# Tiles used in place, four quantisation result buffers, moved loads, and one meeting of the engines fewer in a two-layer macaron block

**Profile.** The page is one execution under the profiler, slowest core; times in us unless marked ns, Lnnn a source line. Parts: engine busy times, 40 slices in busy tenths (PEclk is TensorE's granted clock), DMA queues, the critical chain, the costliest instruction groups (busy, mean ns, idle before and its releaser), DMA issues.

```text
span 3112.2 us, 34410 instructions; the slowest of 8 cores (3081.0 to 3112.2 us)
## 1 busy us (share of the span) xinstructions
PE 2406.0 (77%) x11482; PEld 1009.1 (32%) x11482; DVE 1571.3 (50%) x2385; ACT 1299.1 (42%) x1823; POOL 73.1 (2%) x109
## 2 busy tenths in 40 slices
PE   3888446656763888529999997878777884999998
PEld 1333112222331333214444443323222221444443
DVE  3527934145554435857557545634333112855854
ACT  2437324542211436414325313646566891432531
POOL 0000000001111000000000001000000000000000
PEclk8999777878886999869999998889899997999999
DMA  7000763766657000360101064020200205010000
GB/s 144 27 28 10 191 178 122 239 236 192 204 181 185 29 28 1 135 216 1 54 10 45 28 115 68 7 72 1 68 1 1 75 18 166 1 55 21 35 28 27
DMA packets 125773, 252.14 MB, mean 81 GB/s; under 512 B 16419, under 2 KB 39075, under 8 KB 125604
## 3 DMA queue, kind: packets, MB, share of 16 engines
q1 hardware_dynamic: 79892, 156.61, 15.8%
q0 software_dynamic: 36496, 59.78, 9.3%
q10 hardware_dynamic: 9216, 33.56, 3.3%
HBM read 221.61 MB, written 58.72 MB: 90 GB/s over the span
## 4 chain that ended last, share of the span: by engine, by line
PE 54%; DMA 15%; DVE 13%; ACT 10%; issue 7%; SPq 0%; ACTq 0%; DVEq 0%; POOLq 0%; POOL 0%
PE pbig L1852 14%; PE pb L1870 9%; PE pbig L1870 5%; ACT a1P L1602 5%; PE pb L1453 4%; PE pbig L461 3%; PE pbig L464 3%; PE pb L1544 2%; PE pb L1495 2%; DMA cn<-cn_w 2%; DMA qst<-wfcT 2%; DMA qst<-wprT 2%; DMA xs_a<-a1xr 2%; DMA a0xt<-xs_a 2%; DMA wprq_d<-qout 2%
## 5 line engine op out<-in xcount | busy, mean ns | idle before, releaser
L1852 PE MATMUL pbig<-lnx,wfcq 128*128 128x512 bf16 x2048 | 447.7, 382 | 18.5 <-DVE lnx L1966 18.5
L1602 ACT ACTIVATE a1P<-pbig,a1neg 128x1024 bf16<-128x1024 f32 (+1 forms) x320 | 309.9, 983 | 198.4 <-PE pbig L1524 194.1
L1852 PEld LDWEIGHTS pbig<-lnx,wfcq 128*128 128x128 fp8e4 x2048 | 201.1, 98 | 264.1 <-issue 25.2
L1870 PE MATMUL pb<-gs,wprq 128*128 128x512 bf16 x1280 | 280.2, 379 | 0.0
L1922 ACT ACTIVATE g<-pbig 128x512 bf16<-128x512 f32 x256 | 152.2, 597 | 150.7 <-PE pbig L1852 150.6
L1544 PE MATMUL pb<-a1P,a1v 128*64 128x512 bf16 (+3 forms) x640 | 124.1, 376 | 112.7 <-ACT a1P L1602 51.1
L1997 DVE TENSOR_TENSOR accq<-accq,gsq 128x1024 f32<-128x1024 f32 x120 | 146.9, 1224 | 56.2 <-ACT gsq L1909 56.2
L1870 PEld LDWEIGHTS pb<-gs,wprq 128*128 128x128 fp8e4 x1280 | 125.2, 98 | 153.7 <-issue 4.6
L461 PE MATMUL pbig<-xn,cn 128*128 128x512 bf16 x512 | 128.7, 397 | 54.8 <-DVE xn L739 33.4
L1870 PE MATMUL pbig<-gs,wprq 128*128 128x512 bf16 x768 | 170.9, 381 | 0.0
L1992 DVE TENSOR_TENSOR accs<-accs,g 128x1024 f32<-128x1024 f32 x120 | 146.3, 1219 | 0.0
(11 more groups left out here) (267 smaller groups left out, 3674.5 us busy)
## 6 DMA issues: line engine op xcount, KB each, us to landing
xs_a<-f0fx SPq DMA_DIRECT2D x8, 2048.0 KB, 7.2
qst<-wfcT ACTq DMA_DIRECT2D x32, 512.0 KB, 5.4
qst<-wfcT SPq DMA_DIRECT2D x32, 512.0 KB, 6.5
qst<-wprT ACTq DMA_DIRECT2D x32, 512.0 KB, 7.5
qst<-wprT SPq DMA_DIRECT2D x32, 512.0 KB, 4.1
xt<-xs_a SPq DMA_DIRECT2D x8, 2048.0 KB, 8.7
f0fx<-xT SPq DMA_DIRECT2D x4, 2048.0 KB, 10.9
a0xt<-xs_a SPq DMA_DIRECT2D x4, 2048.0 KB, 12.1
```

The lines of the kernel that those rows point to most:

```text
L1602: S.activation(sb[f"a1P{i % 4}"][:, :, o:GRP], src, AF.Exp, bias=sb["a1neg"][:, t % 2, p:p + 1], scale=0.125).then_inc(*s["a1exp"].up(i))
L1852: i = T.matmul(fcb[m % 3], sb["wfcq"][:, c, m * 128:(m + 1) * 128], lnx[:, c, :], start=(c == 0), stop=(c == 7))
L1870: i = T.matmul(prb[m % 3], sb["wprq"][:, c, m * 128:(m + 1) * 128], sb["gs"][:, c, :], start=(c == 0), stop=(c == 31))
```

**Old kernel.**

| | us |
|---|---|
| median of 3 runs | 3109.25 |
| lowest and highest run | 3106.88, 3338.12 |
| the profiled execution | 3113.83 |
| its span | 3112.2 |
| TensorE busy in the span | 2406.0 (77%) |
| VectorE busy | 1571.3 (50%) |
| ScalarE busy | 1299.1 (42%) |
| DMA share of the chain that ended last | 15% |

**Computes.**

```python
# layer 0
x = x + 0.5 * ffn0(ln(x))                  # coupling stage, first call (a)
x = x + attn0(ln(x))                       # softmax(q k^T / 32) v Wo, causal, one head of width 1024
x = x + 0.5 * ffn0(ln(x))                  # coupling stage, second call (b)
# layer 1
x = x + 0.5 * ffn1(ln(x))                  # call a
x = x + attn1(ln(x))                       # 16 heads of width 64, rope, causal
x = x + 0.5 * ffn1(ln(x))                  # call b

def ffn0(h):                               # three cycles
    gf = global_net(h.mean(axis=1))
    out = h
    for _ in range(3):
        tf = sigmoid(gelu(gelu(gelu(out @ w1 + b1) @ w2 + b2) @ w3 + b3) @ w4 + b4)
        out = out + (0.1 + r * (0.7 * gf + 0.3 * tf - 0.5) * 2.0) * twist(out)
    return out

def ffn1(h):                               # absmean: sign(W) where |W| > mean|W| / 2, else 0
    return layernorm(gelu(h @ absmean(W_fc).T), w, b) @ absmean(W_proj).T
```

**Patch.** The first attention reads the four result tiles of the coupling stage where they lie, and the fence between these two stages is gone; single waits on stores and normalisations stand in for it. The loads of Wv and Wo go to other addresses, behind the last product of G. Quantisation has four result buffers in place of two. The input of the second coupling stage's first group is loaded during the attention, at quantisation piece 112, and cn_w1 after the attention's last product of P and V, ahead of the last residual store. ffn1's first call takes its first group from the tile f0fx0, and its fp8 weights W_fc are loaded during the end of the coupling stage, by GpSimd's queue. Other tiles of ffn1 move to make room.

```diff
@@ alloc
+        at("f0xtC", [128, NCH, GRP], F32, off=r1 + 64 * K)
...
-        at("a0wv", [128, NCH, D], BF16, off=r1 + 32 * K)
-        at("a0wo", [128, NCH, D], BF16, off=r1 + 48 * K)
+        at("a0wv", [128, NCH, D], BF16, off=r1 + 96 * K)
+        at("a0wo", [128, NCH, D], BF16, off=r1 + 112 * K)
...
-            at(f"a0xt{i}", [128, NCH, GRP], F32, off=r1 + (144 + 16 * i) * K)
...
+            at(f"qout{2 + i}", [128, 1024], FP8, off=r1 + (174 + i) * K)
...
-            at(f"xt{i}", [128, NCH, GRP], F32, off=r1 + (120 + 16 * i) * K)
+            at(f"xt{i}", [128, NCH, GRP], F32, off=r1 + (134 - 16 * i) * K)
...
@@ pool_ffn0_weights
-        for w, t in (("cn_w1", "cn1"), ("cn_w2", "cn2"), ...
+        for w, t in (("cn_w1", "cn1"),) * (call == "a") + (("cn_w2", "cn2"), ...
@@ sp_ffn0
         for t in range(NGRP):
-            if t >= 2:
+            if call == "b" and t == 0:
+                continue
+            if t == 3 or t == 2 and call == "a":
@@ sp_a0
-        src = d["xs_a"].rearrange("(c p) t -> p c t", p=128)
-        for t in range(NGRP):
-            if t >= 2:
-                Q.wait_ge(s["lx_n"].sem, s["lx_n"].at(t - 2, "x", 3))
-            Q.dma_start(sb[f"a0xt{t % 2}"], src[:, :, t * GRP:(t + 1) * GRP]).then_inc(*s[f"f0xl{t}"].dma())
-        Q.wait_ge(s["lx_n"].sem, s["lx_n"].at(2, "x", 3))
-        Q.wait_ge(s["lx_n"].sem, s["lx_n"].at(3, "x", 3))
...
+            if n == 112:
+                Q.wait_ge(s["a0mm"].sem, s["a0mm"].at("vt", 3, 7))
+                Q.wait_ge(s["a0st"].sem, s["a0st"].at(0))
+                Q.dma_start(sb["f0xtC"], d["xs_b"].rearrange("(c p) t -> p c t", p=128)[:, :, 0:GRP]).then_inc(*s["f0xl0"].dma("b"))
@@ pool_a0_early
+        G.wait_ge(s["a0mm"].sem, s["a0mm"].at("g", 15))
+        self.pool_a0_weights("vo")
@@ pool_a0
-        self.pool_a0_weights("vo")
...
-                G.dma_start(..., sb[f"qout{n % 2}"]).then_inc(*s[f"qst{n % 2}"].dma(n))
+                G.dma_start(..., sb[f"qout{n % 4}"]).then_inc(*s[f"qst{n % 4}"].dma(n))
                 n += 1
+            if t == 3:
+                G.wait_ge(s["a0pv"].sem, s["a0pv"].at(3, 7))
+                G.dma_start(sb["cn1"], d["cn_w1"].rearrange("(c p) m -> p c m", p=128)).then_inc(*s["f0w_cn1"].dma("b"))
             G.wait_ge(s["a0res"].sem, s["a0res"].at(t, 7))
             G.dma_start(dst[:, :, t * GRP:(t + 1) * GRP], sb["a0xr"]).then_inc(*s["a0st"].dma(t))
@@ act_a0
+        S.wait_ge(s["lx_n"].sem, s["lx_n"].at(2, "x", 3))
+        S.wait_ge(s["f0st2"].sem, s["f0st2"].at("a"))
         for i in range(16):
             self.act_a0_ring(sb["a0Wvo"][:, i // 2, (i % 2) * 512:(i % 2) * 512 + 512], "v", i)
             if i == 1:
-                S.wait_ge(s["lx_n"].sem, s["lx_n"].at(2, "x", 3))
-                S.wait_ge(s["lx_n"].sem, s["lx_n"].at(3, "x", 3))
...
         self.act_a0_norm(0)
+        S.wait_ge(s["lx_n"].sem, s["lx_n"].at(3, "x", 3))
+        S.wait_ge(s["f0st1"].sem, s["f0st1"].at("a"))
+        S.wait_ge(s["f0st3"].sem, s["f0st3"].at("a"))
         self.act_a0_v(0)
@@ dve_a0_cast (dve_a0_ln likewise)
-        V.wait_ge(s[f"f0xl{t}"].sem, s[f"f0xl{t}"].at())
...
-        V.tensor_copy(sb["a0xb"], sb[f"a0xt{t % 2}"]).then_inc(*s["lx_b"].up(t))
+        V.tensor_copy(sb["a0xb"], sb[f"f0fx{t}"]).then_inc(*s["lx_b"].up(t))
@@ dve_quant
             if n >= 66:
-                V.wait_ge(s[f"qst{n % 2}"].sem, s[f"qst{n % 2}"].at(n - 2))
                 V.wait_ge(s["qout"].sem, s["qout"].at(n - 2))
+            if n >= 68:
+                V.wait_ge(s[f"qst{n % 4}"].sem, s[f"qst{n % 4}"].at(n - 4))
...
@@ sp_ffn1
-        load(0)
-        if call == "a":
-            self.f1_wfc(Q, call)
+        if call == "b":
+            load(0)
...
+    def f1_xt(self, call, t):
+        return self.sb["f0fx0" if call == "a" and t == 0 else f"xt{t % 2}"]
@@ dve_ffn1_cast
-        V.wait_ge(s[f"f1x{t % 2}"].sem, s[f"f1x{t % 2}"].at(call, t))
+        if t or call == "b":
+            V.wait_ge(s[f"f1x{t % 2}"].sem, s[f"f1x{t % 2}"].at(call, t))
@@ pe, act, dve, sp (pool likewise)
-        self.fence(T, "ffn0a")
...
@@ pool
             elif ph == "ffn0b":
                 self.pool_ffn0_weights("b")
+                G.wait_ge(self.s["f0pre"].sem, self.s["f0pre"].at("b", 11, 3))
+                self.f1_wfc(G, "a")
```

More of the change, by code:

```diff
@@ L306, in alloc @@
             at(f"lnx{i}", [128, NCH, GRP], BF16, off=r1 + 8 * i * K)
-            at(f"xt{i}", [128, NCH, GRP], F32, off=r1 + (120 + 16 * i) * K)
-        at("xb", [128, NCH, GRP], BF16, off=r1 + 16 * K)
-        at("wprq", [128, 32, D], FP8, off=r1 + 24 * K)
-        at("gs", [128, 32, GRP], BF16, off=r1 + 56 * K)
+            at(f"xt{i}", [128, NCH, GRP], F32, off=r1 + (134 - 16 * i) * K)
+        at("wprq", [128, 32, D], FP8, off=r1 + 16 * K)
+        at("gs", [128, 32, GRP], BF16, off=r1 + 48 * K)
         at("wcols", [128, 32, 4], BF16, off=so["a1tri"])
-        at("wfcq", [128, NCH, 4096], FP8, off=r1 + 88 * K)
+        at("wfcq", [128, NCH, 4096], FP8, off=r1 + 80 * K)
         for i in range(4):
[L314 to L320, removed]
+            at(f"g{i}", [128, 2, GRP], BF16, off=r1 + (150 + 2 * i) * K)
+            at(f"gsq{i}", [128, 2, GRP], BF16, off=r1 + (158 + 2 * i) * K)
+        at("accs", [128, 2, GRP], F32, off=r1 + 166 * K)
+        at("accq", [128, 2, GRP], F32, off=r1 + 170 * K)
+        for n, o in (("hmu", 112), ("hinv", 114), ("ep1", 116), ("ep2", 190)):
+            at(n, [128, GRP], F32, off=r1 + o * K)
+        at("xb", [128, NCH, GRP], BF16, off=r1 + 174 * K)
+        at("xsq", [128, NCH, GRP], BF16, off=r1 + 182 * K)
         at("bvst", [1, D], F32, off=r1)
-        for w, o in (("q", 0), ("k", 88), ("v", 104)):
+        for w, o in (("q", 0), ("k", 80), ("v", 96)):
             at("a1w" + w, [128, NCH, D], BF16, off=r1 + o * K)
@@ L333, in alloc @@
             at(f"a1P{i}", [128, 2, GRP], BF16, off=r1 + (174 + 2 * i) * K)
-        for i, o in enumerate((80, 82, 84, 86, 120, 122, 124, 126)):
-            at(f"a1wo{i}", [128, NCH, 128], BF16, off=r1 + o * K)
+        for i in range(NCH):
+            at(f"a1wo{i}", [128, NCH, 128], BF16, off=r1 + (112 + 2 * i) * K)
         at("a1pvc", [128, GRP], F32, off=r1 + 188 * K)
@@ L350, in fence @@
         e.drain().then_inc(self.s["phase"].sem, 1)
-        e.wait_ge(self.s["phase"].sem, 5 * (self.order.index(name) + 1))
+        e.wait_ge(self.s["phase"].sem, 5 * (self.joined.index(name) + 1))
     def sp_init(self):
@@ L385, in pool_ffn0_weights @@
         s, G, sb, d = self.s, self.G, self.sb, self.d
-        for w, t in (("cn_w1", "cn1"), ("cn_w2", "cn2"), ("cn_w3", "cn3"), ("gc_w1", "gc1t"), ("gc_w2", "gc2t")):
+        for w, t in (("cn_w1", "cn1"),) * (call == "a") + (("cn_w2", "cn2"), ("cn_w3", "cn3"), ("gc_w1", "gc1t"), ("gc_w2", "gc2t")):
             G.dma_start(sb[t], d[w].rearrange("(c p) m -> p c m", p=128)).then_inc(*s["f0w_" + t].dma(call))
@@ L405, in f0_src, with f0_xt @@
         return self.d["xT"] if call == "a" else self.d["xs_b"]
-    def f0_xt(self, t):
+    def f0_xt(self, call, t):
+        if t == 0 and call == "b":
+            return self.sb["f0xtC"]
         return self.sb["f0xtB" if t == 1 else "f0xtA"]
@@ L414, in sp_ffn0 @@
         for t in range(NGRP):
-            if t >= 2:
+            if call == "b" and t == 0:
+                continue
+            if t == 3 or t == 2 and call == "a":
                 Q.wait_ge(s["lx_n"].sem, s["lx_n"].at(call, 0 if t == 2 else 2, "x", 3))
-            Q.dma_start(self.f0_xt(t), src[:, :, t * GRP:(t + 1) * GRP]).then_inc(*s[f"f0xl{t}"].dma(call))
+            Q.dma_start(self.f0_xt(call, t), src[:, :, t * GRP:(t + 1) * GRP]).then_inc(*s[f"f0xl{t}"].dma(call))
         for t in range(NGRP):
@@ L716, in dve_f0_cast @@
             V.wait_ge(s["lx_sq"].sem, s["lx_sq"].at(call, t - 1, 3))
-        V.tensor_copy(sb["f0xb"], self.f0_xt(t)).then_inc(*s["lx_b"].up(call, t))
+        V.tensor_copy(sb["f0xb"], self.f0_xt(call, t)).then_inc(*s["lx_b"].up(call, t))
     def dve_f0_rows_ln(self, call, t):
@@ L729, in dve_f0_xn @@
         s, V, sb = self.s, self.V, self.sb
-        xn, xt = sb["xn"][:, :, t * GRP:(t + 1) * GRP], self.f0_xt(t)
+        xn, xt = sb["xn"][:, :, t * GRP:(t + 1) * GRP], self.f0_xt(call, t)
         V.wait_ge(s["lx_inv"].sem, s["lx_inv"].at(call, t))
@@ L955, in pool_a0 @@
                 G.wait_ge(s["qout"].sem, s["qout"].at(n))
-                G.dma_start(d[("wfcq_d", "wprq_d")[w]].rearrange("(c p) m -> p c m", p=128)[:, c, m0:m0 + 1024], sb[f"qout{n % 2}"]).then_inc(*s[f"qst{n % 2}"].dma(n))
+                G.dma_start(d[("wfcq_d", "wprq_d")[w]].rearrange("(c p) m -> p c m", p=128)[:, c, m0:m0 + 1024], sb[f"qout{n % 4}"]).then_inc(*s[f"qst{n % 4}"].dma(n))
                 n += 1
+            if t == 3:
+                G.wait_ge(s["a0pv"].sem, s["a0pv"].at(3, 7))
+                G.dma_start(sb["cn1"], d["cn_w1"].rearrange("(c p) m -> p c m", p=128)).then_inc(*s["f0w_cn1"].dma("b"))
```

(30 more changed lines are left out.)

**Effect.** The kernel now needs 2.7% less time.

| | before | after |
|---|---|---|
| timed runs, us | 3106.88, 3109.25 | 3021.59, 3024.89 |
| the profiled execution, us | 3113.83 | 3021.59 |
| its span, us | 3112.2 | 3020.0 |
| TensorE busy | 2406.0 (77%) | 2377.9 (79%) |
| VectorE busy | 1571.3 (50%) | 1569.6 (52%) |

The ratio is 0.9727, with a 95% interval of 0.9685 to 0.9769: 85 us on 3109. The cores of one die sometimes run at a lower granted clock in an execution, whatever the kernel, and all times and ratios here leave such executions out. On the page of the kernel after, three of the four rows of slices, now of 75.5 us, are

The account below looks back on a forecast made before the run. Where the change acts, the prediction took the kernel to be bound by handoffs, not by TensorE. Its terms, 35 + 5 + 18 + 8 + 10 = 76 us, took 3109 us to 3033 us, range 3008 to 3064.

Parts of the forecast that it names:

- 35 us at the first start: Coupling stage to first attention: without waits for loads of the stored result, projections resume near 454 us, 35 us saved.
- 5 us for ScalarE's wait in the value fold: Value fold of the first attention: ScalarE no longer waits for the fourth normalisation, some 5 us saved.
- 18 us for four result buffers: Quantisation for the last attention group and the one before: shorter waits from piece 96 on, 18 us saved.
- 8 us at the second start: Second coupling stage's start: early cn_w1 load delays the residual store and meeting, so 8 us saved, not 25 or more.
- 10 us at the third start: Start of ffn1: the load in front of the cast goes, saving 10 us of the 18.77 us wait.
- The granted clock: TensorE's granted clock: claimed to change little, with no time of its own in the sum.

**Why the prediction was right, and which terms were not.**

The prediction was 3033 us, the timed runs are 3022 and 3025. It took 76 us off, the runs 85 and the two profiles 92.

The main cause of the gain is that the first attention no longer loads what the coupling stage has just stored. With the meeting and the loads put back together, and the weight loads of the attention where they had been, the kernel took 3070.6 us; with the meeting alone 3035.1 on the same chip. So the loads in front of the first attention are 35.5 us of the 85. The second cause is the two more result buffers: between the first reciprocal of the attention (it closes the softmax of a group of 512 tokens) and the last, the kernel after is 26.8 us shorter, and with two buffers put back in it this stretch grew by 35.5.

- **35 us at the first start.** The prediction took the wait for the first load (30.85 us, partly hidden behind the folding of Wq with Wk into G) and the waits for the next three off the time to the projections. Measured 35.4, and 34.0 between the kernels with and without the loads. It was right because the trace before named each wait, and nothing else came to bind: the squares that follow the first cast began at 414.9 us, right behind ScalarE's last eviction of G.
- **5 us for ScalarE's wait in the value fold.** Once the projections have resumed, ScalarE waited 5.90 us for the fourth group's normalisation in the kernel before, and 5.89 and 5.90 in the two with the loads put back; in the five without them this wait is gone. How much of it reaches the time is less sure. From the resumed projections to the first reciprocal the two profiles differ by 10.5 us, but the stretch scatters: 173.7, 174.2, 178.5, 178.9 and 180.4 us in the five kernels in which it is the same, 179.0, 181.5 and 184.7 in the three with the old wait. The means differ by 5 us, as forecast, and the ranges overlap. The other 5 of the 10.5 us may be scatter, which would be most of the 7 us by which the profiles show more than the timed runs.
- **18 us for four result buffers.** This term was mis-sized, and it makes up most of what the sum is short: measured 26.8 between the first reciprocal and the last. The prediction put its 18 on groups 2 and 3 and nothing on group 1, where only two load buffers are in use (below piece 96). That split holds: group 1 gained 1.9 us, groups 2 and 3 gained 16.1 and 8.9. There VectorE's waits for stores fell from 58.9 us to 18.8, and waits for loads added 9.9. In group 1 27.2 us of waits for stores became 25.1 for loads. The prediction gives no sum for its 18, and it counted ten quantisations that wait for stores in the last group; the trace before has 14, of which eight wait, 25.3 us in all. The two buffers put back in the changed kernel cost 7.1 us in group 1 as well, more than had been gained there; why was not tested.
- **8 us at the second start.** Measured 7.0, by the two profiles alone, and that 8 came so close is luck: the prediction took it without a sum. It had the early load of cn_w1 (the coupling stage's first weights) delay the last residual store behind it on GpSimd's queue, and by it the meeting. The delay is there: the store landed after 22.6 us, and the meeting ended 30.1 us after the attention's last product (that of P and V), before the change 15.1. Behind the meeting the first product now comes after 19.6 us instead of 41.6, since both the weights and the first group's input are there. So 22 us are won and 15 given back. But the path was not the store alone. With the store issued in front of the load it landed 12.5 us sooner and the meeting ended 30.0 us after the last product of P and V, as late as before that swap: the load and the last piece's store behind it then landed last.
- **10 us at the third start.** Measured 12.1: the wait in front of the cast fell by 10.5 us (18.77 to 8.29), and what is left of it is the wait for the last store. The other 1.6 us lie elsewhere in the stage. No run puts this part back alone.
- **The granted clock** stayed within 0.02 in every stretch from the projections to the end but for 0.72 to 0.75 at the second start, as forecast; it rose from 0.67 to 0.78 in the first, which has less idling.

What the prediction missed altogether is that the removed meeting and the moved weight loads belong together. A meeting by itself costs about 3 to 4 us here, less than the times can resolve. With Wv and Wo issued just ahead of it, it ended at 445.3 us instead of 416.4, and the kernel took 3062 us instead of 3035 (ratios 0.981 and 0.974 on two chips). By these runs, moving those loads without removing the meeting costs 23 to 27 us, about two thirds of what reading in place gains.

That these weights have to go through GpSimd's queue is stated in the Trainium skill, page "DMA: Bandwidth & Descriptors", section "SWDGE vs HWDGE vs iDMA": a transfer that changes the type has to be issued from GpSimd. All transfers of this kernel that change f32 to bf16 are issued there; no run here tried another engine. The page "Perfetto Trace Analysis" of the Trainium skill, section "DMA Instruction — SWDGE (GPSIMD)", says that the profiled end of such an instruction is the end of writing descriptors and not of the transfer. This case's trace agrees: with the meeting put back, the load of Wo shows 0.89 us on GpSimd and lands 27.6 us after its issue.

**What to carry to other kernels.**

A tile that one stage stores and the next loads again is worth a look at the addresses: if it can stay where it is, the gain is the sum of the waits for those loads, and it can be read from the trace before. Ahead of a meeting of all engines, count what GpSimd's queue has in flight as part of the meeting; prefetch there only if the meeting goes too, or issue the loads behind it (3035 us instead of 3062 here). Where a wait names a store, look at how many load buffers stand behind it: the two more result buffers gained 25 us over two groups with five load buffers and 1.9 in a group with two. (The first of the two groups has its first six pieces still with two.)

**What was not expected of the hardware.**

A drain on GpSimd did not end before the loads in flight on its own queue had landed, though no instruction there waited for them: issued at 416.3 and 417.1 us, the second landed at 444.7 us and the engines were released at 445.3. On all eight cores the first cast behind the meeting began 0.52 us after that landing. With the same two loads issued behind the meeting it was over at 416.4 us. SyncE met at the first meeting only behind its own waits for the stores, so these runs do not say whether another engine's drain does the same.

In the second meeting GpSimd also waits for two stores, the residual's and the last piece's, and in the kernel after these landed last (899.8 and 900.0 us, the load of cn_w1 at 893.5); the drain is not needed to explain its end. With the store in front of the load two explanations stay open beside each other: the last piece's store is issued behind the load and lands with it (915.8 and 915.5 us). Whether the drain alone would hold that meeting was not tried.
